# Dividing attention values between two VectorE block transposes instead of turning them on TensorE

**Profile.** One profiled execution on the slowest core, in us unless ns is written; L12 is line 12 of the kernel. 1 busy time (PEld: TensorE's weight loads), 2 busy tenths in 40 slices (PEclk: granted clock), 3 DMA queues, 4 the chain that ended last, 5 costly groups with the idle time before them and its releaser, 6 DMA issues.

```text
span 3868.6 us, 50938 instructions
## 1 busy us (share of the span) xinstructions
PE 3565.9 (92%) x18408; PEld 2639.9 (68%) x18408; DVE 2526.1 (65%) x4046; ACT 1491.5 (39%) x2317; POOL 1501.4 (39%) x1834
## 2 busy tenths in 40 slices
PE   7878999999999999999999999999999999988674
PEld 5756786687767876687767876687767886664321
DVE  6755677567765776567664776567764776466348
ACT  5523433434252434434242534434242434316113
POOL 3421462246323552246323552245323652232128
PEclk9989999999999999999999999999999999987789
DMA  6567533355324534354334534354335533333304
GB/s 250 181 222 271 196 135 137 104 204 171 131 99 159 196 120 144 105 213 154 131 105 172 188 108 148 114 213 143 131 105 182 183 123 122 121 102 108 120 22 153
DMA packets 173797, 578.98 MB, mean 150 GB/s; under 512 B 14727, under 2 KB 14983, under 8 KB 168174
## 3 DMA queue, kind: packets, MB, share of 16 engines
q1 hardware_dynamic: 169854, 568.38, 41.3%
q10 hardware_dynamic: 3696, 7.34, 0.5%
HBM read 490.21 MB, written 84.93 MB: 149 GB/s over the span
## 4 chain that ended last, share of the span: by engine, by line
PE 58%; DVE 21%; issue 8%; POOL 7%; ACT 3%; DMA 3%; SPq 0%; DVEq 0%; ACTq 0%; POOLq 0%
PE ps_P L1942 21%; PE ps_Y L1942 9%; PE ps_E L1942 6%; PE ps_O L1942 4%; PE ps_O L2179 4%; PE ps_T L2148 3%; PE ps_E L2162 3%; PE ps_T L1942 2%; DVE roped L1401 2%; DVE pf L1463 2%; DVE stats L1367 1%; DVE ps_T L1600 1%; DVE roped L1395 1%; DVE row_max L1607 1%; POOL X L867 1%
## 5 line engine op out<-in xcount | busy, mean ns | idle before, releaser
L1942 PE MATMUL ps_P<-XnT_hi,w_ring 128*128 128x512 f32 x3328 | 1073.5, 404 | 41.0 <-DVE hf L1627 12.3
L1942 PEld LDWEIGHTS ps_P<-XnT_hi,w_ring 128*128 128x128 f32 x3328 | 602.0, 190 | 210.2 <-issue 73.5
L1942 PE MATMUL ps_P<-XnT_lo,w_ring 128*128 128x512 f32 x1664 | 655.1, 394 | 0.0
L984 POOL TENSOR_TENSOR hT_lo<-hf,hT_hi 128x512 fp32r<-128x512 f32 x128 | 164.8, 1288 | 874.8 <-ACT hT_hi L1055 874.8
L1207 ACT ACTIVATE probs<-ps_E 128x1024 f32<-128x1024 f32 x320 | 328.2, 1026 | 375.6 <-PE ps_E L2162 375.1
L874 POOL TENSOR_TENSOR pT_lo<-pf,pT_hi 128x512 fp32r<-128x512 f32 x256 | 346.3, 1365 | 302.7 <-ACT pT_hi L1055 302.7
L1607 DVE TENSOR_REDUCE row_max<-ps_T 128x4 fp32r<-128x1024 f32 x420 | 375.0, 916 | 10.3
L1942 PEld LDWEIGHTS ps_P<-XnT_lo,w_ring 128*128 128x128 f32 x1664 | 315.2, 189 | 69.9
L1600 DVE TENSOR_TENSOR ps_T<-ps_T,mask 128x512 f32<-128x512 f32 x300 | 176.2, 587 | 280.6 <-PE ps_T L2148 279.3
L1942 PE MATMUL ps_Y<-w_big,hT_hi 128*128 128x512 f32 x848 | 312.8, 414 | 14.9 <-POOL hT_lo L984 9.3
L885 POOL TENSOR_TENSOR sines<-swapped,sinT 128x512 f32<-128x512 f32 x160 | 224.8, 1405 | 171.6 <-ACT swapped L1055 165.4
(11 more groups left out here) (320 smaller groups left out, 7342.5 us busy)
## 6 DMA issues: line engine op xcount, KB each, us to landing
w_ring<-split_dram SPq DMA_DIRECT2D x412, 512.0 KB, 3.5
w_big<-split_dram SPq DMA_DIRECT2D x64, 2048.0 KB, 7.7
dec<-decay SPq DMA_DIRECT2D x32, 1024.0 KB, 5.0
split_dram<-w_ring SPq DMA_DIRECT2D x58, 512.0 KB, 4.2
split_dram<-w_big SPq DMA_DIRECT2D x36, 512.0 KB, 4.8
wo1w<-split_dram SPq DMA_DIRECT2D x8, 2048.0 KB, 7.6
gatew<-split_dram SPq DMA_DIRECT2D x7, 2048.0 KB, 11.9
X<-raw_f SPq DMA_DIRECT2D x46, 256.0 KB, 4.5
```

The source lines that it names most:

```text
L984: pool.tensor_tensor(hT[1][:, m % IC, :], hf[:, m % 2, :], hT[0][:, m % IC, :].bitcast(F32), ALU.subtract).then_inc(*h_lo.hit(n, m))
L1942: last = pe.matmul(dst, stat[s_], mov[m_], start=first_ and k == 0, stop=last_ and k == n - 1, **kw)
```

**Timings so far.**

| what | value |
|---|---|
| measured, median of 3 | 3866.43 us (3863.62 to 3871.39) |
| span of the profiled execution | 3868.6 us |
| PE busy | 3565.9 us (92%), 18408 instructions |
| DVE busy | 2526.1 us (65%), 4046 instructions |
| ACT busy | 1491.5 us (39%) |
| POOL busy | 1501.4 us (39%) |
| chain that ended last | PE 58%, DVE 21%, issue 8%, POOL 7%, ACT 3%, DMA 3% |

**Reference program.**

```python
scores = jnp.einsum('bhtd,bhsd->bhts', q, k) / math.sqrt(HD)      # H = 32, HD = 16
mask = jnp.triu(jnp.full((T, T), -jnp.inf, dtype=scores.dtype), k=1)
attn = jax.nn.softmax(scores + mask[None, None, :, :], axis=-1)
y = jnp.einsum('bhts,bhsd->bhtd', attn, v)
y = y.transpose(0, 2, 1, 3).reshape(B, T, D)
return y @ wo.T
```

**Change tried.** ACT no longer copies the values, and PE turns neither them nor the output. At step 15 of a group DVE transposes bank `O` in 32x32 blocks into `yT[:, 0]`: now the partitions are tokens within blocks of 32, and each block of 32 columns holds one head's 16 values and its sum. At step 16 DVE takes the reciprocals and multiplies in place, at step 17 it transposes back into `yT[:, 1]`. The SP queue then sends the four heads with four DMAs (16 partitions x 2 KB each) to their places in `y_heads`, which has the output features on partitions. The tile is the old `y1`. At slot 39 ACT and DVE split `y_heads` by feature chunk rather than by token tile, and the first output product waits for all four chunks.

```diff
+def scale_at(i):
+    return group_at(i, 16)
...
+        y_heads = y1[:, :, :]
...
+            def heads_in(c, g):
+
+                sp.wait_ge(*back.need(c, g))
+                if c == NB - 1 and g == 0:
+                    sp.wait_ge(*gate_out.need(c - 1))
+                for h in range(4):
+                    at = 64 * (g % 2) + HD1 * h
+                    sp.dma_start(y_heads[at:at + HD1, g // 2, :], yT[32 * h:32 * h + HD1, 1, :]).then_inc(y_in.sem, 16)
...
+                            if back_at(i_) is not None:
+                                heads_in(c, back_at(i_))
...
-                            sp.wait_ge(*back.need(c, KV1 - 1))
+                            sp.wait_ge(*y_in.need(c, KV1 - 1))
...
-                if values_at(i) and values_at(i)[1]:
-                    g = values_at(i)[0]
-                    if c * KV1 + g >= 2:
-                        act.wait_ge(back.sem, c * KV1 + g - 1)
-                    act.wait_ge(*pv1.need(c, g, 1))
-                    copy(yT[:, g % 2, :], ps["O"][:, :]).then_inc(*yT_done.hit(c, g))
...
-                            for t in range(NT):
-                                front_high("y", c, t, FB[t], YnT)
+                            act.wait_ge(*pv1.need(c, KV1 - 1, 1))
+                            for k in range(KD):
+                                act.wait_ge(*y_in.need(c, 2 * k + 1))
+                                copy(YnT[0][:, k, :], y_heads[:, k, :]).then_inc(*front_hi["y"].hit(c, k))
...
+                if values_at(i) and values_at(i)[1]:
+                    g = values_at(i)[0]
+                    if c * KV1 + g >= 1:
+                        dve.wait_ge(back.sem, c * KV1 + g)
+                    dve.wait_ge(*pv1.need(c, g, 1))
+                    dve.transpose(yT[:, 0, :], ps["O"][:, :]).then_inc(*yT_done.hit(c, g))
+                tokens_ = yT[:, 0, :].rearrange("p (n d) -> p n d", d=32)
+                g = scale_at(i)
+                if g is not None:
+                    dve.wait_ge(*yT_done.need(c, g))
+                    dve.reciprocal(rden[:, g % 2, :], tokens_[:, :, HD1:HD1 + 1].rearrange("p n a -> p (n a)")).then_inc(*den_done.hit(c, g))
+                    dve.wait_ge(*den_done.need(c, g))
+                    dve.tensor_tensor(tokens_[:, :, 0:HD1], tokens_[:, :, 0:HD1], rden[:, g % 2, :].unsqueeze(2).to_broadcast([P, 4 * NT, HD1]),
+                                      ALU.mult).then_inc(*y_scaled.hit(c, g))
                 g = back_at(i)
                 if g is not None:
-                    back_bank = ps[spare(at, c == NB - 1)[0]][:, :].rearrange("p (i h d) -> p (i h) d", h=4, d=32)
-                    dve.wait_ge(*back.need(c, g))
...
-                    dve.reciprocal(rden[:, g % 2, :], back_bank[:, :, HD1:HD1 + 1].rearrange("p n a -> p (n a)"))\
-                        .then_inc(*den_done.hit(c, g))
...
-                    dve.tensor_tensor(y1[:, :, g * 4 * HD1:(g + 1) * 4 * HD1].rearrange("p i (h d) -> p i h d", h=4),
...
+                    if c * KV1 + g >= 1:
+                        dve.wait_ge(y_in.sem, 64 * (c * KV1 + g))
+                    dve.wait_ge(*y_scaled.need(c, g))
+                    dve.transpose(yT[:, 1, :], yT[:, 0, :]).then_inc(*back.hit(c, g))
...
-                            for t in range(NT):
-                                front_low("y", c, t, FB[t], YnT)
+                            for k in range(KD):
+                                dve.wait_ge(*front_hi["y"].need(c, k))
+                                low(YnT[1][:, k, :], y_heads[:, k, :], YnT[0][:, k, :]).then_inc(*front_lo["y"].hit(c, k))
...
-            def values_back(c, g, s):
-                pe.wait_ge(*yT_done.need(c, g))
-                dst = fill(spare(s, c == NB - 1)[0], y1_done.need(c, g))
-                for i in range(NT):
-                    last = pe.transpose(dst[:, cols(i)], yT[:, g % 2, cols(i)], ident[:, :])
-                last.then_inc(*back.hit(c, g))
...
-                if back_at(i) is not None:
-                    values_back(c, back_at(i), s)
...
-                        if s == FRONT_Y_AT:
-                            for t in range(NT):
-                                transposed("y", c, t, FB[t], y1[:, t, :], y1_done.need(c, KV1 - 1))
...
-                            pe.wait_ge(*front_lo["y"].need(c, t))
+                                pe.wait_ge(*front_lo["y"].need(c, KD - 1))
```

More of the change, by code:

```diff
@@ L473, in build, with listed @@
         front_order = [(k, b, t) for k, b in front_order for t in range(NT)]
-        def listed(name):
+        def listed(name, order):
             s_ = sem("s_" + name)
-            one = Listed(s_, None, front_order)
+            one = Listed(s_, None, order)
             return {k: one.of(k, one.hits) for k in FRONTS}
-        front, front_hi, front_lo = listed("front"), listed("front_hi"), listed("front_lo")
+        front = listed("front", [key for key in front_order if key[0] != "y"])
+        front_hi, front_lo = listed("front_hi", front_order), listed("front_lo", front_order)
         proj, vals = count("proj", NB, KV0, NU + 1), count("vals", NB, NT)
@@ L507, in build @@
         masked, pv1 = count("masked", NB, KV1, NT), count("pv1", NB, KV1, 2)
-        yT_done, back, den_done, y1_done = (count(k, NB, KV1) for k in ("yT", "back", "den", "y1"))
+        yT_done, den_done, y_scaled, back = (count(k, NB, KV1) for k in ("yT", "den", "y_scaled", "back"))
+        y_in = count("y_in", NB, KV1, step=64)
         wo1, y_copy = count("wo1", NB, NT), count("y_copy", NB, NT)
@@ L1575, in step @@
                 g = back_at(i)
                 if g is not None:
-                    back_bank = ps[spare(at, c == NB - 1)[0]][:, :].rearrange("p (i h d) -> p (i h) d", h=4, d=32)
-                    dve.wait_ge(*back.need(c, g))
-                    if c * KV1 + g >= 2:
-                        dve.wait_ge(y1_done.sem, c * KV1 + g - 1)
-                    dve.reciprocal(rden[:, g % 2, :], back_bank[:, :, HD1:HD1 + 1].rearrange("p n a -> p (n a)"))\
-                        .then_inc(*den_done.hit(c, g))
@@ L1583, in step @@
-                    dve.wait_ge(*den_done.need(c, g))
-                    if c == NB - 1 and g == 0:
-                        dve.wait_ge(*gate_out.need(c - 1))
-                    dve.tensor_tensor(y1[:, :, g * 4 * HD1:(g + 1) * 4 * HD1].rearrange("p i (h d) -> p i h d", h=4),
-                                      back_bank[:, :, 0:HD1].rearrange("p (i h) d -> p i h d", h=4),
-                                      rden[:, g % 2, :].rearrange("p (i h) -> p i h", h=4).unsqueeze(3)
-                                      .to_broadcast([P, NT, 4, HD1]), ALU.mult).then_inc(*y1_done.hit(c, g))
+                    if c * KV1 + g >= 1:
+                        dve.wait_ge(y_in.sem, 64 * (c * KV1 + g))
```

**Predicted.** PE was taken to set the time beside feed-forward work. Terms of -49 us (PE's transposes), +10 us (new PE waits) and +8 us (last attention) summed to -31 us, about 3835 us; predicted 3834 us, range 3812 to 3864.

**Outcome.** The kernel needs nearly the same time, 0.25% more.

The changed kernel takes 3876.23 us (median of 11, 3873.83 to 3880.14), the kernel before 3866.43 us (median of 11, 3861.18 to 3871.39): a ratio of 1.0025, with an interval of 1.0016 to 1.0034, so 6 to 13 us slower. The forecast was 3834 us.

A forecast was written before the change was run, and what follows sets the result against it.

The forecast's parts named there:

- the second term: Beside feed-forward work: DVE's passes ahead of the mask and maximum cause new PE waits, entered in the sum as +10 us.
- PE's own time (42 to 56 us less): Beside feed-forward work: 336 of PE's 384 dropped transposes save 0.126 to 0.167 us each, 42 to 56 us.
- the lower bound of each: PE time per dropped transpose, put at about 0.126 us, from a 0.67 us run of four with one 0.293 us fill overlapping.
- 7 to 14 us of new waits: Beside feed-forward work: DVE's passes precede the mask and maximum that free score banks; PE waits 1 to 2 us per batch.
- The waits of DVE for PE's transposes that the forecast counted as gone: DVE no longer waits for PE's transposes, 43.3 us in 35 waits.
- The rival that was named: The two passes delay score banks at every group, DVE limits the slots: about 3894 us; slower by over 0.2% given 0.12.
- what was charged (5 to 12 us): Last attention, without feed-forward: DVE's passes and one DMA flight, less PE's 6 to 8 us back: net 5 to 12 lost.
- DVE's 10 to 16 us: DVE's added 128x512 passes, some 10 to 16 us per batch; in the last attention largely on the path.

**Why the forecast of 31 us faster came out 10 us slower.**

The forecast added up -49 us for PE's missing transposes, +10 us for new waits of PE beside feed-forward work, and +8 us for the last sequence. By the traces the same sum reads -38 us, +26 us for DVE's work in the wrong place, +11 us for a wait that PE's transposes had hidden and the forecast put at nothing, and +9 us: 7 to 8 us slower, inside the measured 6 to 13 us. The failed step is the second term: it priced DVE's added work as if it fell on average idle time, and the work stands where DVE has next to none.

**PE's own time (42 to 56 us less) was somewhat high as work and wrong as time.** PE is busy 41.1 us less in the trace for all 384 transposes. The forecast took 0.126 us for the lower bound of each, as 0.67 us for a run of four less one fill of 0.293 us; that leaves 0.377 us, of which 0.126 is a third and not a fourth. The fourth, 0.094 us, would have made the lower bound 32 us. In a middle sequence the missing transposes are worth some 5.5 us, an estimate from the stretches of the traces: 2.3 us within the score steps, 0.9 us between the last scores and the last exponential, 2.3 us ahead of the output product. The last two came off in full, and the DMAs stayed hidden there, as forecast. The first did not: PE turned the values just ahead of the scores of step 2, and those scores have to wait for DVE's row maximum anyway, because one pair of banks serves all scores. With three of four value transposes taken from the kernel before, and DVE's work as it was, the kernel got 8.3 us faster (4 to 11), where 18 to 25 us would have come if PE's time were the price, less some 4 us lost in the last sequence. The last mask of a middle sequence came only 0.16 us earlier: PE's wait for the row maximum took up the rest.

**The main cause is where DVE's added work stands; this term was mis-sized.** The forecast charged 7 to 14 us of new waits, with DVE idle 30% of the stage in view. But the reciprocal, the product and the second block transpose stand in a stretch of each group, from the mask of score step 0 to that of score step 2 (a group has five score steps, each a mask and a row maximum on DVE for scores that PE has just made), in which DVE idles 0.2 us at most in the five groups that meet them. The kernel before had its reciprocal and product in that stretch too, later in it; so the transpose, 0.70 us, is what is new there, and the 0.65 us of the other two now stand ahead of step 1 and delay its mask by 0.6 to 0.7 us in each of the five groups. Nearly all of each delay stays, and the last mask of a sequence comes 3.0 us later than before. The waits of DVE for PE's transposes that the forecast counted as gone (43.3 us in the whole) lay elsewhere: only 0.3 us of them fell among the score steps of a middle sequence.

Two further kernels show it. With only the reciprocal and the product moved behind the maximum of step 1, the mask of step 1 was on time and that of step 2 as late as ever, and 8 us of the whole came back (3868.2 us). With those two and the second transpose moved to score steps 3 and 4, where DVE idles 1.2 and 2.2 us, the same instructions took 3848.9 us: 27 us less than the change, 18 us less than the kernel before. So the place costs 3.7 us in each of seven sequences (the last mask 3.0 us later than before with the change, 0.7 us earlier than before with the work moved), 26 us in all. The hidden wait costs 1.6 us each, 11 us, since of the 2.3 us within the score steps only 0.7 came off even with the work moved. That makes 37 us where 10 were charged, and it ate all of the 5.5 us per sequence but 0.2. One reservation: the move also took the reciprocal and the product out of a stretch in which the kernel before had them. No kernel was run with the second transpose alone moved, so how the 3.7 us divide between it and those two is not shown.

**The rival that was named is what happened, only less of it.** It said that the two passes delay the score banks at every group, and gave 3894 us, with all of DVE's 1.2 us per group on the path. Measured are 0.6 us per group, in five of the eight groups of a sequence. Only the part that stands in the packed stretch counts, and the first transpose, in front of which DVE idled 2.55 us, is free.

**The last sequence, which has the attention alone, lost what was charged (5 to 12 us), mostly for other reasons.** It is 8.9 us longer by the trace: 3.7 us in the probabilities, 2.7 us between the last exponential and the output product, 2.5 us in the output product. The 2.7 us are the flight of the last four DMAs: ACT starts its last copy 3.8 us after the second transpose ends, and with those DMAs left out that stretch is 8.6 us instead of 11.4. The Trainium skill gives a DMA on the path of GpSimd a fixed cost of about 2.0 us, most of it the receipt of the write (page "DMA: Bandwidth & Descriptors", section "Anatomy of one DMA — SWDGE (gpsimd) path"); here the DMAs are issued by SyncE and the flights took 1.8 to 6.3 us, 2.6 in the median, so the shortest ones lie near that figure. The 2.5 us of the output product go with a granted clock of 0.81 where it was 1.00, so PE ran part of it at the lower of its two levels (1.2 and 2.4 GHz), after it had stood idle 7.7 us of the 11.4 us ahead of it where it had stood idle 3.0 of 8.7. The Trainium skill says that the gate sets the clock by how busy PE has been (page "TensorE: Matmul & The Clock Gate", section "What's actually happening"); the trace agrees in direction. The forecast put DVE's 10 to 16 us largely on the path here. That was wrong for groups 1 to 4, which take 13.65 us as before. Two kernels show that PE's work weighs more in this stage than DVE's passes: with three of four value transposes missing and DVE's work as it was, the probabilities took 103.8 us, nearly the 104.2 us of the change, and with 48 idle transposes given to PE on top of the change they took 98.4 us.

**What stays open.** Of the 3.7 us in the last sequence's probabilities, 2.5 us lie in group 5 (13.16 for 10.63 us, granted clock 0.74 for 0.84). With three of four value transposes missing and DVE as before, that group took 11.95 us at 0.72, and the group behind it lost 1.3 us (10.89 for 9.63 us, 0.68 for 0.82). So less work for PE, and the lower clock with it, can account for most of the loss; what DVE's passes add to it in group 5 is not divided by the runs.

**What to carry to other kernels.**

An engine's idle share over a stage does not say whether work can be added to it. Look in its timeline, within one period, for the span between two of its waits, and put new work where it idles; here moving the same instructions by two steps was worth 27 us. And before counting the work taken from the bottleneck engine as time, see what it does next: if that is a wait which the work was hiding, only the rest of it comes off.

**What the runs showed of the hardware that was not expected.**

Adding work to PE made a stretch shorter. With PE work that nobody reads, the last sequence's groups 1 and 4 were granted 0.87 and 1.00 of the clock instead of 0.75 and took 12.73 and 11.58 us instead of 13.63 and 13.65. The other way round, taking three of four value transposes from PE and leaving DVE's work as it was made the probabilities of the last sequence 3.3 us longer. In the output product of the last sequence, at a granted clock of 0.81, PE needed 13.2 us for the 48 products that took 10.7 us at 1.00.
